# A gate product folded into GpSimd's value scaling, and the order of GpSimd's work around the down weights

## The diff under test

The VectorE instruction that made `gatem` (halfm times gate) is gone, twice (once for each batch). GpSimd's two scaling instructions for each batch take the gate and the halfm column as two scalars. For batch 1 they stand right behind the rotation of tile 7, and the norm of tile 1 follows them; the first piece of the down weights comes after these two, and in the next round the norm of tile 2 comes ahead of the second piece.

```diff
-        gatem = sb("gatem", [P, NB, 2])
...
         def values(engine, ops, b):
 
-            engine.wait_ge(s_gatem, b + 1)
+            engine.wait_ge(s_gate, b + 1)
             engine.wait_ge(s_sel, b + 1)
             v4 = sel[:, b, V_AT:V_AT + KVW].rearrange("p (h d) -> p h d", d=HD)
             for j in range(2):
-                ops.tensor_scalar(vblk[:, b, :, j, 0:HD], v4, gatem[:, b, j:j + 1], None, ALU.mult).then_inc(s_vblk, 1)
+                ops.tensor_scalar(vblk[:, b, :, j, 0:HD], v4, gate_sel[:, b:b + 1], halfm[:, j:j + 1], ALU.mult, ALU.mult).then_inc(s_vblk, 1)
...
                 if g == G - 1:
                     for n in range(LOWS_BEFORE):
                         hid_low(n)
+                if g == 1:
+                    values(pool, nc.gpsimd, 1)
+                norm1(g)
                 if g <= DW_PIECES:
                     low(dw_lo, dw, dw_hi, g - 1, DW_PIECES, s_dw_hi, s_dw_lo)
-                norm1(g)
-                if g == 1:
-                    values(pool, nc.gpsimd, 1)
...
                 v.reciprocal(gate_sel[:, b:b + 1], eg1[:, b:b + 1]).then_inc(s_gate, 1)
-                dve.wait_ge(s_gate, b + 1)
-                v.tensor_scalar(gatem[:, b, :], halfm, gate_sel[:, b:b + 1], None, ALU.mult).then_inc(s_gatem, 1)
-
             def key_blocks(b):
```

More of the change, by code:

```diff
@@ L188, in layer_kernel @@
         names = """warm xhi xlo xhi1 xlo1 wqkv_hi wqkv_lo gu_hi gu_lo dw_hi dw_lo lo_sum flagp flag order row identb ones eps half mb2 h hT impb imp ownp impc iotap rank S2 eg eg1 gate
-            qkv qraw qc qs qr qTp qT selp sel kc ks krep kT kblk gatem vblk maskT
+            qkv qraw qc qs qr qTp qT selp sel kc ks krep kT kblk vblk maskT
             scores nmax sh pr prTp prT pv rden o oTp oT wo y1 st1 mv1 ve1 rs1 nm1 x1 x1Tp x1T x1lo
@@ L194, in layer_kernel @@
          s_gate, s_qkv, s_qraw, s_qc, s_qs, s_qr, s_qTp, s_qT, s_selp, s_sel, s_kc, s_ks, s_krep, s_kT,
-         s_kblk, s_gatem, s_vblk, s_maskT, s_scores, s_nmax, s_sh, s_pr, s_prTp, s_prT, s_pv, s_rden, s_o,
+         s_kblk, s_vblk, s_maskT, s_scores, s_nmax, s_sh, s_pr, s_prTp, s_prT, s_pv, s_rden, s_o,
          s_oTp, s_oT, s_wo, s_y1, s_st1, s_mv1, s_ve1, s_rs1, s_nm1, s_x1, s_x1Tp, s_x1T, s_x1lo, s_gup, s_sil,
```

## What the kernel has to compute

```python
imp = (gelu(x @ W1 + b1) @ W2 + b2)[..., 0]        # importance of each token
idx = sort(top_k(imp, 64))                         # 64 keys of 512
k, v = split(x[idx] @ Wkv)                         # 4 kv heads of 16
q = rope(x @ Wq); k = rope(k, idx)                 # 16 heads of 16
attn = softmax(where(idx > pos, -1e9, q @ k.T * SCALE))
attn = attn * sigmoid(imp[idx])                    # the gate, by key
x = layernorm(x + (attn @ v) @ Wo)
g, u = (x @ gate_w.T) * gate_s, (x @ up_w.T) * up_s
x = layernorm(x + ((silu(g) * u) @ down_w.T) * down_s)
```

## Baseline

| | before |
|---|---|
| median of 3 runs | 110.13 us |
| profiled execution | 110.63 us, span 108.9 us |
| granted TensorE clock, mean | 0.994 |
| TensorE busy | 98.8 us (91%) |
| VectorE busy | 76.3 us (70%) |
| GpSimd busy | 70.8 us (65%) |
| ScalarE busy | 67.2 us (62%) |
| chain that ended last, TensorE's share | 64% |

### Its profile

One profiled execution on the slowest core, in us unless ns is written; L12 is line 12 of the kernel. 1 busy time (PEld: TensorE's weight loads), 2 busy tenths in 40 slices (PEclk: granted clock), 3 DMA queues, 4 the chain that ended last, 5 costly groups with the idle time before them and its releaser, 6 DMA issues.

```text
span 108.9 us, 2103 instructions
## 1 busy us (share of the span) xinstructions
PE 98.8 (91%) x657; PEld 78.9 (73%) x657; DVE 76.3 (70%) x185; ACT 67.2 (62%) x145; POOL 70.8 (65%) x111
## 2 busy tenths in 40 slices
PE   5949999999999999797999999999989999999910
PEld 2325998676887778584787889978868787899900
DVE  1059947768999999998477886175744684588882
ACT  5015557489949758494495556837475537786870
POOL 7200899999799999998935050506985444599830
PEclk9999999999999999999999999999999999999997
DMA  2999996000000000000000000000000000000334
GB/s 73 247 315 385 403 371 259 0 6 0 0 3 0 12 0 0 0 0 0 0 6 0 0 0 6 0 0 0 0 0 6 3 0 0 0 9 0 119 122 145
DMA packets 3899, 6.78 MB, mean 62 GB/s; under 512 B 1328, under 2 KB 2736, under 8 KB 3632
## 3 DMA queue, kind: packets, MB, share of 16 engines
q1 hardware_dynamic: 3744, 6.43, 17.2%
q10 hardware_dynamic: 144, 0.20, 0.7%
HBM read 5.59 MB, written 1.05 MB: 61 GB/s over the span
## 4 chain that ended last, share of the span: by engine, by line
PE 64%; DVE 9%; POOL 6%; issue 6%; ACT 6%; DMA 5%; POOLq 0%; DVEq 0%; ACTq 0%
PE bank L995 10%; PE bank L902 7%; PE bank L979 6%; PE twins L1041 6%; PE twins L1052 5%; DMA xT_mem<-xT_dram 5%; PE bank L1052 5%; PE bank L913 4%; PE twins L968 4%; PE bank L1041 4%; PE bank L1021 3%; PE twins L965 2%; PE bank L942 2%; PE twins L876 2%; DVE nmax L759 1%
## 5 line engine op out<-in xcount | busy, mean ns | idle before, releaser
L995 PE MATMUL bank<-vblk,prT 128*128 128x34 f32 x128 | 15.9, 269 | 1.3 <-ACT prT L566 0.8
L995 PEld LDWEIGHTS bank<-vblk,prT 128*128 128x128 f32 x128 | 15.6, 192 | 1.9 <-ACT prT L566 1.0
L290 DVE SCALAR_TENSOR_TENSOR sh<-twins,early,pr 128x512 f32<-128x512 f32 (+1 forms) x12 | 9.0, 750 | 11.2 <-ACT pr L500 11.0
L500 ACT ACTIVATE pr<-twins,early 128x512 f32<-128x512 f32 (+1 forms) x12 | 8.2, 685 | 9.5 <-PE twins L1052 9.5
L759 DVE TENSOR_REDUCE nmax<-twins 128x8 f32<-128x512 f32 x16 | 10.9, 683 | 3.7 <-PE twins L968 3.7
L406 POOL TENSOR_TENSOR hid_lo<-sh,hid_hi 128x512 fp32r<-128x512 f32 x7 | 9.0, 1291 | 6.1 <-ACT hid_hi L506 6.0
L1041 PE MATMUL twins<-xT_hi,gu_hi 128*128 128x512 f32 x44 | 12.7, 406 | 0.0
L566 ACT ACTIVATE prT<-bank 128x512 f32<-128x512 f32 x16 | 9.6, 598 | 4.3 <-PE bank L979 4.2
L1052 PE MATMUL twins<-xT_lo,gu_hi 128*128 128x512 f32 x44 | 12.0, 391 | 0.0
L590 ACT ACTIVATE pr<-sh 128x512 f32<-128x512 f32 x16 | 10.1, 631 | 3.0 <-DVE sh L763 2.8
L763 DVE TENSOR_TENSOR sh<-twins,nmax 128x512 f32<-128x512 f32 x16 | 11.1, 692 | 0.5
(11 more groups left out here) (132 smaller groups left out, 248.9 us busy)
## 6 DMA issues: line engine op xcount, KB each, us to landing
ffn_mem<-gu_dram SPq DMA_DIRECT2D x1, 1408.0 KB, 8.2
xT_mem<-xT_dram SPq DMA_DIRECT2D x2, 512.0 KB, 6.3
xT_mem<-x_dram SPq DMA_DIRECT2D x1, 1024.0 KB, 5.3
out_dram<-ffn_mem SPq DMA_DIRECT2D x8, 128.0 KB, 1.7
ffn_mem<-dw_dram SPq DMA_DIRECT2D x1, 768.0 KB, 9.6
wqkv<-wqkv_dram SPq DMA_DIRECT2D x1, 384.0 KB, 6.1
wo<-wo_dram SPq DMA_DIRECT2D x1, 256.0 KB, 6.8
early<-early_dram ACTq DMA_DIRECT2D x1, 199.0 KB, 2.6
```

The costliest lines, as they stand in the source:

```text
L290: nc.vector.scalar_tensor_tensor(out=hidf[0:rows, n % 3, :], in0=up, scalar=us[0:rows, i:i + 1], in1=sil[0:rows, n % 2, :], op0=ALU.mult, ...
L995: last = mm(pv_bank[:, at:at + 2 * (HD + 1)], prT[:, k % 3, j, :], vblk[:, g // NT, kv, :, :], start=True, stop=True)
```

## On the chip

The kernel now needs 1.0% less time.

The changed kernel takes 109.1 us (median of four runs, 108.96 to 109.19) against 110.22 us before (109.98 to 110.51, four runs), a ratio of 0.9896 with a 95% interval of 0.9868 to 0.9924. The prediction was 108.9 us in 108.4 to 109.5. The profiled execution took 109.16 us, with a span of 107.4 us. In this document a ratio leaves out executions that took over 1.5% longer than the fastest of the same kernel.

A forecast was written before the change was run, and what follows sets the result against it. The prediction took TensorE to bound the kernel, with hardly a gap between 35 and 69 us. It summed 110.13 - 0.57 - 0.76 + 0.1 = 108.9 us, with 108.4 to 109.5 as the range.

The forecast's parts named there:

- The step on the gate product: VectorE, batch 1: the 128x2 gatem product takes 1.76 us because it is held until GpSimd's gu_lo subtraction ends.
- the first gap: TensorE's weighting at 45.09 us idles 0.57 us for o; without the gatem product that idle time goes.
- Both gaps: TensorE's idle times before the weightings at 45.09 and 51.88 us, 0.57 and 0.76 us, both claimed to go.
- The term for what is given back: At TensorE's flag product: the second down piece ends later, ScalarE's sum waits about 1.1 us; costs 0.1 us at most.
- The chain that TensorE waits for: Second down piece ends near 55.4 us, ScalarE's sum over it waits, the flag product behind just meets TensorE at 57.7.
- The rival: ScalarE's late sum and transposed copy hold TensorE at flag product and next transposes: 110.8 us; slower by over 0.5%: 0.03.
- the second gap: TensorE's weighting at 51.88 us idles 0.76 us for batch 1's values, not the named prT copy; moving them removes it.

## Looking back

### Why the prediction was right in the total, and where its terms were off

The main cause of the gain is the new place of batch 1's values in GpSimd's order. TensorE's first weighting with them had stood idle 0.76 us; GpSimd had started them at 50.89 us and now starts them at 46.89. With the order changed alone, and the gate product left on VectorE, the kernel took 109.34 us, against 109.1 for the whole change and 110.2 before. The prediction put this gap beside a first one of 0.57 us, which the gate product caused, added up both, and took off 0.1 us for a wait that would come up later.

The step on the gate product was right in its mechanism. The prediction took the 1.76 us of a 128x2 product on VectorE to be a hold by GpSimd's 1.69 us subtraction beside it. A 128x2 product put beside another subtraction of GpSimd took 1.31 us and ended with it (51.54 and 51.52 us); with GpSimd idle it took 0.21. A 128x1 product took 0.20 and 0.19. The Trainium skill, in SBUF — State Buffer, section "Who interferes with whom", says that an instruction of VectorE in a two-port mode, which a tensor_scalar can enter, and a GpSimd instruction exclude each other for the whole instruction; by that rule a held product ends with GpSimd's instruction, and the trace agrees. The section also says that the one issued first gets the ports. By the start times of the rows the product of the kernel before came first, 0.04 us ahead of the subtraction (41.24 and 41.28 us), and it was the one held, while the subtraction took 1.69 us, about what it takes without the product beside it (1.68 us in the changed kernel). So in these rows the start time does not tell which of the two is held.

What the prediction did not say is that the saving from the first gap needs the other one. With the product folded away alone, TensorE reached the values' wait 0.73 us sooner and stood there longer, 1.56 us instead of 0.76, because GpSimd's own queue set when the values were ready. The stretch from the last weighting ahead of the first gap (half tile 5) to the first one behind the second (half tile 8) took 10.52 us, as before the change, and the ten executions of that kernel had a median of 111.5 us, against 110.3 for the kernel before. So adding up the two gaps was sound for both parts together, and would have been wrong for the fold on its own. In the whole change the fold's share is small too: from half tile 5 to half tile 11, the first behind the flag product, TensorE took 17.86 us, against 18.01 with the order changed alone.

Both gaps were undersized. Idle times of 0.57 and 0.76 us were taken from the rows; start to start, TensorE won 0.73 and 0.92 us (6.79 us from half tile 6 to half tile 8 before, 5.87 with the order changed alone). The idle time in a row counts from the modelled end of the matmuls ahead, and back to back the next group starts before that end. In the changed kernel four transposes that take 0.66 us from 43.49 are followed by the weighting at 43.98, which is 0.17 us before their end. A pause takes this overlap away as well, and the first weighting behind one lasts 1.05 us instead of 0.98, which gives 0.07 us more for each gap.

The term for what is given back was the step that failed: 0.1 us predicted, 0.77 measured. The chain that TensorE waits for was read rightly. The norm ahead of the second down piece made it end at 55.06 us, ScalarE's sum waited 1.50 us for it, and the flag product started at 57.43 us, 0.27 us before the 57.7 predicted, in an execution whose instructions ran about 0.3 us ahead of the other's from early on. But TensorE came there earlier than reckoned, since the two gaps had been worth 1.79 us and not 1.33, and these 0.46 us went straight into the wait: with the 0.1 us forecast they make the 0.55 us that the row lists. The rest of the 0.77, about 0.2 us, lies at both ends of the wait and had no term: before the change the flag product started 0.06 us ahead of the end of the transposes in front of it, and the scores followed 0.12 us behind its start, where now it is 0.27. With the values first and both down pieces ahead of the norms, the stretch around the flag product went from 3.19 back to 2.43 us (2.42 before the change), and the kernel took 108.54 us. So the reordering of the norm costs the change 0.76 us in that stretch, and 0.56 us between the medians.

The two errors nearly cancel: 1.79 us won instead of 1.33, and 0.77 lost instead of 0.1, give about 1.0 us instead of 1.2. For the most part this is no luck. Once TensorE has to wait at the flag product, the late chain sets its time there, and that chain was predicted well; what the gaps are worth beyond it drops out. What stays is the 0.2 us at the ends of the wait, and that it was small beside the range is luck. The rival, that ScalarE's late sum would hold TensorE for more than both gaps gave (110.8 us), had the right place, but the hold cost 0.77 us against 1.79 won.

Reading the second gap against the profile's label was right. The row named a copy of the transposed probabilities, but the weighting needs the copy before that one, and the values had ended 0.10 us before it started. With the gate product folded away alone, the copy named had ended 0.92 us before the weighting. With the values put behind the second down piece as well, the pause became 3.19 us and ended 0.09 us behind them.

### What to carry to other kernels

Before adding up two gaps on the busiest engine, ask which engine ends the later one: if it is an engine that never waits for the first, removing the first gap only lengthens the second. An instruction moved ahead of another in one queue is paid for by the one that now comes later, so the consumer of that one has to be followed as well; here the values alone had to move, and leaving the down pieces ahead of the norms took the kernel from 109.1 to 108.54 us. Where two chains meet within a few tenths of a microsecond in the forecast, the term needs a range as wide as the errors of both.

### What the runs showed of the hardware that was not expected

A 128x2 product on VectorE took 0.21 us by itself, and 1.31 and 1.76 us beside GpSimd's subtractions of 1.82 and 1.69 us, while one of 128x1 took 0.20 us beside the 1.82 us subtraction and 0.19 by itself.

A pause of TensorE can cost far more than itself. With the gate product folded away alone, TensorE paused 1.5 us before batch 1's first weighting. Two profiled executions of that same kernel took 110.09 and 113.40 us: in the first the granted clock was 1.00 through the whole attention stage, in the second it fell to 0.50 about 2 us after the pause had ended, and stayed there from 54 to 60 us. The same kernel with the values behind the second down piece paused 3.19 us; all four runs took 114.2 us or more, with a median of 116.49, and in the profiled one the clock was 0.50 from 54 to 62 us. That is over 6 us more than the 110.09 us of the shorter pause at full clock, for 1.63 us more of pause. The Trainium skill, in TensorE: Matmul & The Clock Gate, Part 1, describes two levels, 1.2 and 2.4 GHz; the rows agree, with 0.50 and 1.00, and values between only in windows in which the clock changed. The kernel before, with pauses of 0.57 and 0.76 us, showed 1.00 in this stage. What decides between the two outcomes at 1.5 us is not shown.
